# Another order at the first FFN's entry, shared banks for narrow row blocks, and group 1's head loads one store earlier

## The edit

At the entry, GpSimd's four low parts of the first weights go to VectorE, two before and two after the low part of the first chunk. The first chunk is transposed tile by tile as its norm's tiles come. The first hidden tile's products run in the order low weight, high weight, then low input, and the step waits for the input's high part alone. Chunk 1's norm joins those of chunks 2 and 3 inside the first step; GpSimd's casts of the tables wait for the third normalised chunk; ScalarE issues a Gelu on a small tile first and waits for the bias table later.

In the row blocks, (0, 0) and (4, 1), and (1, 0) and (5, 1), each pair of equal width, share a bank and one reduction with two results; their masks are written first. The four steps become two.

The loads of group 1's heads follow stores 10 to 12 instead of 11 to 13.

```diff
         def pe_step(pe, p, at, prev):
...
+            begin = p.k == 0 and c == 0
...
-            pe.wait_ge(xT_ready, s - CHUNKS + 1)
+            if begin:
+                pe.wait_ge(xTh_done, 1)
+            else:
+                pe.wait_ge(xT_ready, s - CHUNKS + 1)
...
-                for wp, xp in PARTS:
+                parts = ((1, 0), (0, 0), (0, 1)) if begin and j == 0 else PARTS
+                for wp, xp in parts:
+                    if begin and j == 0 and xp == 1:
+                        pe.wait_ge(xT_ready, 1)
...
-                if p.k == 0 and c == 0 and j == 1:
+                if begin and j == 5:
                     pe_transpose_chunk(pe, 1)
...
         def act_step(act, p, at, prev):
...
-                if p.k == 0 and c == 0 and j == 2:
+                if p.k == 0 and c == 0 and j == 5:
                     act_affine(act, 1, 1, 0)
...
         def dve_step(dve, p, at, prev):
...
+                if p.k == 0 and c == 0:
+                    for _ in range((2, 1, 3, 1, 0, 1, 0, 0)[j]):
+                        late.pop(0)()
+                elif late and (c == 0 or j == 0):
                     late.pop(0)()
...
+        def dve_first_norms(dve):
+            return dve_norm(dve, 1, 1, False, 0, 1, CHUNKS - 1)
...
         def dve_entry(dve, p):
...
-            for part in dve_norm(dve, 0, 0, False, 0, 0):
+            for part in dve_norm(dve, 0, 0, False, 0, 0, first=True):
                 part()
-            dve.wait_ge(x_loaded[1], 16)
+            entry_low(dve, nc.vector, p, (0, 1))
+            dve_low_input(dve, 0, 0)
+            entry_low(dve, nc.vector, p, (2, 3))
             dve.wait_ge(xn_ready, 1)
-            second = dve_norm(dve, 1, 1, False, 0, 1)
-            for part in second[:-1]:
-                part()
-            dve_low_input(dve, 0, 0)
-            second[-1]()
...
         def sp_project_a0(sp, load):
...
-                if n == V_FROM + 5:
+                if n == V_FROM + 4:
                     sp.wait_ge(k_ones, 2)
-                for g, first in enumerate((4, V_FROM + 5)):
+                for g, first in enumerate((4, V_FROM + 4)):
...
-        ROW_STEPS = [(4, 0), (0, 0), (5, 0), (6, 0), (3, 0), (2, 0), (1, 0), (4, 1), (7, 0), (6, 1), (7, 1), (5, 1)]
+        ROW_STEPS = [[(4, 0)], None, [(5, 0)], [(6, 0)], [(3, 0)], [(2, 0)], [(1, 0), (5, 1)], None,
+                     [(7, 0)], [(6, 1)], [(7, 1)], [(0, 0), (4, 1)]]
...
             def rows(g, u, p):
...
+                blocks = ROW_STEPS[u]
+                together = len(blocks) > 1
...
+                if together:
+                    for n in range(len(blocks)):
+                        masks(n)
+                for n, (qt, kc) in enumerate(blocks):
                     for a in range(2):
...
+                                                   start=not together, stop=together or not diagonal,
+                                                   skip_group_check=together)
+                if not together:
+                    masks(0)
...
         def dve_attend_a0(dve):
...
-                    nc.vector.tensor_reduce(nmx[:, g % 2, at:at + 1], src[:, 0:width], AX.X, ALU.max, negate=True)\
-                        .then_inc(ring_free, 1)
+                    to, of = nmx[:, g % 2, at:at + 1], src[:, 0:width]
+                    if blocks == 2:
+                        to = nmx[:, g % 2, at:at + GROUP * QT + 5:GROUP * QT + 4]
+                        of = src[:, 0:2 * width].rearrange("p (n w) -> p n w", n=2)
+                    nc.vector.tensor_reduce(to, of, AX.X, ALU.max, negate=True).then_inc(ring_free, 1)
...
         def _(pool):
...
-            entry_low(pool, nc.gpsimd, phase(0), range(4))
+            pool.wait_ge(xn_ready, 3)
             pool.wait_ge(tab_loaded, 32)
...
         def _(act):
-            act.wait_ge(tab_loaded, 32)
             act.wait_ge(tab_ready, 1)
+            nc.scalar.activation(rowsum[:, 0, 0:KD], gT[:, 0:KD], ACT.Gelu)
...
                     entry_high(act, p, (2, 3))
+                    act.wait_ge(tab_loaded, 32)
```

More of the change, by code:

```diff
@@ L166, in build @@
         w_first = sem("w_first")
+        xn_tile = sem("xn_tile")
         lnb_loaded = sem("lnb_loaded")
@@ L249, in phase @@
             p.s0 = p.g0 + CHUNKS * entries - EARLY * early
-            p.norms0 = p.g0 + entries + early + 2
+            p.norms0 = p.g0 + entries + early + 1
             p.tab = 1 if p.l1 else 0
@@ L321, in pe_transpose_chunk, with pe_transpose_first @@
             last.then_inc(tr_ready, 1)
+        def pe_transpose_first(pe):
+            for t in range(TPC):
+                if t < TPC - 1:
+                    pe.wait_ge(xn_tile, t + 1)
+                else:
+                    pe.wait_ge(xn_ready, 1)
+                for k in range(KD):
+                    last = nc.tensor.transpose(ps[:, TPS + k, t * PART:(t + 1) * PART],
+                                               xn[:, t, k * PART:(k + 1) * PART], ident[:])
+            last.then_inc(tr_ready, 1)
         def pe_step(pe, p, at, prev):
@@ L340, in mm1 @@
                             xT[:, xp, k, bass.ds(c * CHUNK, CHUNK)], start=first,
-                            stop=(wp, xp) == (0, 0) and k == KD - 1)
+                            stop=(wp, xp) == parts[-1] and k == KD - 1)
                         first = False
@@ L458, in dve_take, with dve_norm @@
                 wait_apart(dve, (x_updated, CHUNKS * p.k + c + 1))
-        def dve_norm(dve, s, c, inner, xb_made, before, chunks=1, early=None):
+        def dve_norm(dve, s, c, inner, xb_made, before, chunks=1, early=None, first=False):
             n = [0]
@@ L478, in src, with statistics @@
                 return rb[:, t, :] if inner else x[:, bass.ds(c * TPC + t, 1), :]
-            def statistics():
-                for t in range(tiles):
+            def statistics(chunk=None):
+                for t in range(tiles) if chunk is None else range(chunk * TPC, (chunk + 1) * TPC):
                     last = nc.vector.bn_stats(stats[:, t, :], src(t))
-                link(last)
+                if chunk in (None, chunks - 1):
+                    link(last)
             def variance():
@@ L514, in apply @@
                                                    ALU.subtract, ALU.mult)
+                    if first and t < TPC - 1:
+                        last.then_inc(xn_tile, 1)
                 last.then_inc(xn_early if early else xn_ready, 1)
-            return [statistics, variance, newton, newton, newton] + [lambda k=k: apply(k) for k in range(chunks)]
+            if chunks == 3:
+                stats_parts = [lambda k=k: statistics(k) for k in range(chunks)]
+            else:
+                stats_parts = [statistics]
+            return [*stats_parts, variance, newton, newton, newton] + [lambda k=k: apply(k) for k in range(chunks)]
         def dve_low_input(dve, s, c):
@@ L535, in dve_step @@
                 if c == 0:
[L536 to L540, removed]
+                    late_norm[:] = dve_first_norms(dve) if p.k == 0 else dve_late_norm(dve, p)
                 late = late_norm[:-1] if c == 0 else late_norm[-1:]
@@ L545, in dve_step @@
                                  prev[1] - of.s0 + of.norms0)
+            if p.k == 0 and c == 0:
+                dve.wait_ge(x_loaded[1], 16)
+                late.pop(0)()
+                for half in (2, 3):
+                    dve.wait_ge(x_loaded[half], 16)
             for j in range(HT):
                 low(j)
-                if late and (c == 0 or j == 0):
+                if p.k == 0 and c == 0:
+                    for _ in range((2, 1, 3, 1, 0, 1, 0, 0)[j]):
+                        late.pop(0)()
+                elif late and (c == 0 or j == 0):
                     late.pop(0)()
-                if opening and (c, j) == (1, 5):
-                    dve_low_input(dve, p.s0 - 1, EARLY + 1)
-                if p.k == 0 and c == 0 and j == 3:
+                if p.k == 0 and c == 0 and j == 4:
                     dve_low_input(dve, 1, 1)
@@ L565, in dve_step @@
                     parts = parts[2 if j >= 4 else 1:]
+                if opening and (c, j) == (1, 5):
+                    dve_low_input(dve, p.s0 - 1, EARLY + 1)
             assert not parts and not late
@@ L1239, in rows_of @@
                 g, (u, p) = j // T_GROUP, divmod(j % T_GROUP, 2)
-                todo.append(("U", g, u, p))
+                if ROW_STEPS[u]:
+                    todo.append(("U", g, u, p))
                 if j % T_GROUP == T_GROUP - 1:
@@ L1324, in row_step @@
         def row_step(u):
-            qt, kc = ROW_STEPS[u]
-            return qt, kc, min(CHUNK, (qt + 1) * PART - kc * CHUNK), kc == qt // 4
+            qt, kc = ROW_STEPS[u][0]
+            return min(CHUNK, (qt + 1) * PART - kc * CHUNK), kc == qt // 4
         def ring_bank(item):
@@ L1337, in ring, with causal @@
                 return bank
-            def causal(a, dst, turned, part):
+            def causal(a, dst, turned, part, first=None):
```

(31 more changed lines are left out.)

## What the kernel has to compute

```python
x = x + 0.5 * _L0_ffn_ref(_layernorm(x, axis=-1), proj1, proj1_bias, proj2, proj2_bias, ...)
x = x + _L0_attn_ref(_layernorm(x, axis=-1), Wq, Wk, Wv, Wo)   # 16 heads of 16, causal, RoPE
x = x + 0.5 * _L0_ffn_ref(...)
x = x + 0.5 * _L1_ffn_ref(...)    # 6 blocks, a layernorm between them
x = x + _L1_attn_ref(...)
x = x + 0.5 * _L1_ffn_ref(...)
# _L0_ffn_ref: h = gelu(x @ proj1.T + bias); h @ proj2.T + bias2
```

## The kernel as it stood

| | us |
|---|---|
| median of 3 runs | 2631.1 |
| lowest, highest | 2626.42, 2639.3 |
| the profiled execution | 2626.75 |
| its span in the profile | 2624.8 |
| TensorE busy | 2517.0 (96%) |
| VectorE busy | 1837.5 (70%) |
| ScalarE busy | 1392.1 (53%) |
| GpSimd busy | 401.0 (15%) |

### One profiled run, no edit

The page is one execution under the profiler, slowest core; times in us unless marked ns, Lnnn a source line. Parts: engine busy times, 40 slices in busy tenths (PEclk is TensorE's granted clock), DMA queues, the critical chain, the costliest instruction groups (busy, mean ns, idle before and its releaser), DMA issues. The chain is left out here.

```text
span 2624.8 us, 49577 instructions
## 1 busy us (share of the span) xinstructions
PE 2517.0 (96%) x16744; PEld 2100.9 (80%) x16744; DVE 1837.5 (70%) x4034; ACT 1392.1 (53%) x2454; POOL 401.0 (15%) x305
## 2 busy tenths in 40 slices
PE   6998999899999999998999999999999999999999
PEld 6864454488888888887888888888877788888888
DVE  6677777567777767766777777777777677677673
ACT  4524555655555555545555555555555555555553
POOL 2031000101222122212011011010010321221220
PEclk9998889899999999999999999999999999999999
DMA  4054322000000000000000000000000000000000
GB/s 164 1 148 77 50 28 58 33 1 33 32 0 33 32 0 32 20 0 20 2 21 21 1 20 21 1 20 1 20 33 1 33 33 3 30 32 26 5 1 32
DMA packets 19134, 73.80 MB, mean 28 GB/s; under 512 B 3344, under 2 KB 8208, under 8 KB 15632
## 3 DMA queue, kind: packets, MB, share of 16 engines
q1 hardware_dynamic: 18960, 71.78, 9.7%
HBM read 61.02 MB, written 10.49 MB: 27 GB/s over the span
## 5 line engine op out<-in xcount | busy, mean ns | idle before, releaser
L372 PEld LDWEIGHTS ps<-w,hid 128*128 128x128 f32 x5376 | 699.2, 190 | 57.1 <-DVE rb L453 13.6
L372 PE MATMUL ps<-w,hid 128*128 128x256 f32 x5376 | 719.5, 283 | 1.8 <-DVE rb L453 1.5
L337 PE MATMUL ps<-xT,w 128*128 (+1 forms) x2688 | 705.3, 398 | 10.0 <-DVE xT L522 10.0
L530 DVE TENSOR_TENSOR hid<-gel,hid 128x512 fp32r<-128x512 f32 x448 | 397.0, 896 | 341.1 <-ACT hid L413 333.1
L407 ACT ACTIVATE gel<-ps,b 128x512 f32<-128x512 f32 x448 | 307.3, 686 | 550.1 <-issue 542.7
L337 PEld LDWEIGHTS ps<-xT,w 128*128 128x128 f32 x2688 | 479.0, 190 | 88.9 <-issue 10.3
L413 ACT ACTIVATE hid<-gel 128x512 fp32r<-128x512 f32 x448 | 272.4, 620 | 0.0
L905 PE MATMUL ps<-pT,v_sb 128*128 128x512 f32 (+3 forms) x1152 | 260.8, 357 | 1.6 <-DVE pT L1029 1.6
L879 PE MATMUL ps<-k_sb,q_sb 128*128 128x512 f32 (+3 forms) x1152 | 253.4, 353 | 3.7 <-ACT p_lo L971 2.3
L1018 DVE TENSOR_REDUCE negmax<-ps 128x1 f32<-128x128 f32 (+7 forms) x256 | 192.4, 752 | 77.7 <-PE ps L882 76.3
L1559 DVE TENSOR_REDUCE nmx<-ps 128x1 f32<-128x512 f32 (+3 forms) x384 | 196.1, 553 | 68.1 <-PE ps L1342 40.4
(11 more groups left out here) (139 smaller groups left out, 2909.8 us busy)
## 6 DMA issues: line engine op xcount, KB each, us to landing
wraw<-in_wffn SPq DMA_DIRECT2D x12, 2048.0 KB, 8.2
wraw<-in_w_a SPq DMA_DIRECT2D x8, 1280.0 KB, 5.5
qk_dram<-rope_hl SPq DMA_DIRECT2D x16, 512.0 KB, 3.1
xT<-qk_dram SPq DMA_DIRECT2D x48, 128.0 KB, 5.5
x<-in_x SPq DMA_DIRECT2D x4, 512.0 KB, 8.1
xb<-in_wffn SPq DMA_DIRECT2D x2, 1024.0 KB, 7.1
rot<-in_rot SPq DMA_DIRECT2D x1, 2048.0 KB, 15.6
xb<-in_wffn SPq DMA_DIRECT2D x1, 2048.0 KB, 14.9
```

Of the source, the lines that this page charges most:

```text
L337: last = nc.tensor.matmul(ps[:, HPS + j % 4, :], w[par][:, wp, 0, k * HIDDEN + j * PART:k * HIDDEN + (j + 1) * PART], xT[:, xp, k, bass.ds ...
L372: last = nc.tensor.matmul(y_ps[:, t, :], hid[:, hp, j % 4, t * PART:(t + 1) * PART], w[par][:, wp, 1, j * DIM:(j + 1) * DIM], start=j == 0 ...
L530: nc.vector.tensor_tensor(hid[:, 1, j % 4, :], gel[:, j % 4, :], hid[:, 0, j % 4, :].bitcast(f32), ALU.subtract).then_inc(low_done, 1)
```

## Measured

Change in run time: -1.3%.

| | before | after |
|---|---|---|
| median, us | 2628.76 (4 runs) | 2597.07 (4 runs) |
| lowest, highest, us | 2625.71, 2639.3 | 2593.02, 2599.99 |
| span of the profiled execution, us | 2624.8 | 2594.5 |
| mean granted TensorE clock in it | 0.981 | 0.989 |
| TensorE busy, us | 2517.0 | 2492.7 |

By the medians the kernel became 31.7 us faster; the ratio over all runs is 0.9871, with a 95% interval of 0.984 to 0.9903. (The kernel before has one run more here than in the table ahead of the change.) The forecast was 2610 us, 2600 to 2622.

What follows compares the result with a forecast made beforehand. The prediction had TensorE held back in two stretches, the entry and the first attention. Entry 8, load wait 4, slow stretch 5 and row maxima 4 sum to 21 us, giving 2610 us, 8 times in 10 between 2600 and 2622.

Steps and rivals of the forecast that it cites:

- the shared banks of the row blocks: First attention: TensorE waits 21.8 us for row maxima; sharing removes 64 of 384 reductions, worth 4 us.
- The entry: Kernel start: the high part's copy alone opens the first products; TensorE begins about 8.8 us earlier, 8 us kept.
- the stages behind are its own: Behind TensorE's first product at the entry: the reason given for keeping 8 of about 8.8 us.
- The head loads: First attention: loading group 1's heads one store earlier removes TensorE's wait of 4.04 us, worth 4 us.
- the slow stretch behind it: First attention, behind the wait for group 1's heads: the clock has halved; some 5 us to gain.
- The shared blocks' danger that I named: Row blocks: banks held until all products land, 0.8 us for each of 32 pairs, loads still missing: about 2645 us; slower 0.04.

## Review

### Why the prediction was wrong in size

The forecast of 2610 us had the direction and the places right. The measured 2597.07 us lies below its range, because one term, the shared banks of the row blocks, was put at 4 us and is worth much more: 18.1 us with that part of the change alone (2612.39 us against 2630.47, interval 16 to 28), and 12 to 14 us on top of the other two parts. The rest of the change, the entry and the loads together, was forecast at 17 us and measured 19.0 (2611.46 us, interval 15 to 28).

**The row blocks (forecast 4 us, measured 18.1 alone, 12 to 14 beside the rest).** I priced them as a share of the 21.8 us that TensorE waited for row maxima. That was the wrong row. These waits fell by 7.3 us, but others grew: from the first to the last group of the first attention the time that TensorE is not busy rose from 23.1 to 26.3 us, while its busy time fell from 228.8 to 211.1. Two other things carry the gain.
- TensorE's busy time at one clock got shorter. A group of heads at full clock takes 31.13 us instead of 32.25, TensorE is busy 28.05 us of it instead of 29.06 with the same number of products, and its idle time stays near 3.1 us. Over eight groups that is an estimated 9 us. VectorE's fewer reductions are not the reason: with all 384 made again, on shared banks, a group takes 31.25 us and the kernel 2598.79.
- The clock was halved less. Sharing left a place of the plan empty behind the first wide block of each group. In the kernel before, the block that stood there waited 0.55 us for a bank, until 1.4 us behind the product that turns the row maxima, and there the clock fell from 2.4 to 1.2 GHz in four of the groups. With the empty place the same wait comes 2.2 us later, and no kernel's profile shows such a fall. With the place moved two blocks on, and nothing else, wait and falls came back, and the gain was 26.6 us (2605.45 against 2632.05) instead of 31.7; the intervals of the two overlap, so the wait and the falls show this, and the time alone does not. The mean granted clock rose from 0.9796 to 0.9857 with the row blocks alone, and the kernel before gains 1.6 us for each 0.001 of clock over 60 runs: an estimated 10 us. That share is argued from the line of the runs, since no run set the clock alone. Nothing in my sum stood for this, though the diff's empty places were plain to read.

In the Trainium skill, "TensorE: Matmul & The Clock Gate", section "Terms", the cost of a throttled stretch is given as about its time multiplied by one minus the clock's ratio, so half of it here. The runs show less: 0.001 of clock is 5.2 us of halved time and cost 1.6 us, some 0.3 us for each; the measurement decides.

**The entry (forecast 8 us, 8.5 in the trace).** TensorE's first product came 8.1 us earlier, against 8.8 forecast: the high part's copy ended at 14.45 us and not at 13.9. Of that 1.8 us were lost again in the first step, where VectorE's norm of the later chunks falls behind; "the stages behind are its own" missed this. With the statistics moved forward 1.4 us of it came back. In exchange a line that I read as part of this entry also serves the openings of the second and the last FFN, and gains 1.1 us at each. The two errors cancel, which is luck. Alone, the entry's edits measured 16.5 us (interval 10 to 22). A clock of 0.9822 goes with 4 us of what exceeds 8.5; the other 4 have no account, and whether the entry has a hand in that clock is not settled.

That GpSimd's low parts stretched VectorE's tiny operations was read rightly. With them back on GpSimd, four VectorE operations took 5.44 us instead of 1.38 and TensorE started 3.6 us later. In the Trainium skill, "SBUF — State Buffer", section "SBUF: two separate sides" says that a GpSimd instruction and some kinds of VectorE instruction share a port pair, which the one that starts first holds for its whole length while the other is blocked. The trace agrees: the four end 0.14 us behind GpSimd's subtractions (14.61 against 14.47 us).

**The head loads (forecast 4 us for the wait and 5 for the slow stretch behind it).** The wait was worth what it showed: alone, the earlier loads gained 4.1 us (interval 1.6 to 9.7), and with the loads two stores later a wait of 11.5 us came and the whole change lost 15.5. The 5 us for the slow stretch were wrong: with the wait gone and nothing else changed, the clock was halved there for 34.1 us, against 23.9 with the wait, and the mean clock stayed (0.9800 against 0.9796). I took what lay behind the wait for its effect.

**The sum.** Entry 6.2, later openings 2.3, loads 3.3 (4.04 less the 0.73 us left), groups 9, and the clock's 0.9796 to 0.9875 at 1.6 us for 0.001, 12.6: together 33.4 against 31.7 us measured. The terms are read from different runs, so a difference of 2 us is within what they can tell; the sum fits the cause but does not prove it. The three parts alone add up to 38.7 us, so they overlap; where, is open. The shared blocks' danger that I named, banks held until all products land, did not show.

What stays open: why the clock falls at some of the groups with that wait and not at others; why the stretch near 200 us is slow in every kernel, for 13.7 to 34 us in those that wait for no load; and why most kernels with the empty place have a slow stretch later, in the change one of 13.7 us from 313.0 us on.

### What to carry to other kernels

Where the clock changes in a trace, read the last waits before each fall, and look whether the same wait stands elsewhere without one. In the kernel before a wait of 0.55 us went with four stretches of 3.4 to 10.2 us at half clock, and after the change a wait of 0.51 us, 2.2 us later, with none: moving one block of work out of that place can be worth more than shortening the wait. Price a regrouping of small products by TensorE's busy time over a whole group at one clock, not by the waits that it may remove alone, and look whether the time not busy fell at all. When a kernel's time scatters, put its runs beside their granted clock first; two versions are then compared by their work and by their clock apart.

### What the hardware showed that I had not expected

- The time of one unchanged kernel followed its mean granted clock: 60 runs between 2621.65 and 2642.51 us lay along a line of 1.6 us for 0.001 of clock.
- An order of the same blocks, with the same busy time in a group (28.96 us of TensorE against 29.06), brought the clock to 0.9722 from 0.9796 and cost all that the entry and the loads had gained.
- A wait of 4 us did not cause the slow stretch right behind it; waits of half a microsecond, in a fixed place, went with falls of the clock in all seven kernels that have them there (20 falls in seven profiles), and in the other seven waits as long, 2.2 us later, had none within 3 us.
